# A gate stage's norm sums moved to TensorE, its column pools made trees, and its steps reordered

### What does this kernel compute?

```python
def _zpool(x, axis):
    return jnp.stack([jnp.mean(x, axis=axis), jnp.max(x, axis=axis)], axis=1)
# L0 gate: x is (64, 512, 7, 7), float32
def _L0_conv_ref(x, conv_w, conv_b, bn_w, bn_b, bn_rm, bn_rv):
    g_hw = _gate(_zpool(x, 1), conv_w, conv_b, bn_w, bn_b, bn_rm, bn_rv, 0)   # pools over channels
    g_ch = _gate(_zpool(x, 3), conv_w, conv_b, bn_w, bn_b, bn_rm, bn_rv, 1)   # pools over the row's 7 values
    g_cw = _gate(_zpool(x, 2), conv_w, conv_b, bn_w, bn_b, bn_rm, bn_rv, 2)   # pools over the column's 7 values
    gate = (g_hw[:, None, :, :] + g_ch[:, :, :, None] + g_cw[:, :, None, :]) * (1.0 / 3.0)
    return x * gate
...
def quantize_to_mxfp4(w, block_size=BLOCK_SIZE):
    K, N = w.shape
    wb = w.reshape(K // block_size, block_size, N)
    amax = jnp.max(jnp.abs(wb), axis=1, keepdims=True)
    exp = jnp.floor(jnp.log2(jnp.maximum(amax, 1e-30))) - 2.0
    scales = jnp.exp2(exp)
    x = wb / scales
    idx = jnp.digitize(jnp.abs(x), FP4_MIDS)
    q = jnp.sign(x) * FP4_GRID[idx]
    return (q, scales)
...
def _ln_c(v, eps=1e-06):
    m = jnp.mean(v, axis=1, keepdims=True)
    s = jnp.var(v, axis=1, keepdims=True)
    return (v - m) / jnp.sqrt(s + eps)
...
x = x + _L0_conv_ref(_ln_c(x), ...)          # the gate stage
t = _to_tokens(x)
t = t + _L0_ffn_ref(_ln_t(t), ...)           # feed-forward with the quantised weights
x = _from_tokens(t, x)
x = x + _L1_conv_ref(_ln_c(x), ...)          # recurrence over the image's columns
t = _to_tokens(x)
t = t + _L1_ffn_ref(_ln_t(t), ...)           # mixture of experts
return _from_tokens(t, x)
```

### Which lines change?

The sums of a norm chunk over the four channel tiles are accumulated by TensorE from four matmuls (mean) or four per group of 98 positions (variance), and GpSimd's additions for these chunks are dropped. On VectorE a quarter's first normalisation, its channel maximum and the second chunk's centring stand ahead of the codes of the first weight piece. The two column reductions become four elementwise operations each, whose intermediate results lie in `gate`. All four channel tiles of the first gate addition are on VectorE, none on GpSimd. ScalarE writes the column gate with the column index innermost, as the second gate addition reads it. A quantised piece takes nine counted steps instead of eleven: the scale is the power of two itself, in bfloat16, and the thresholds are divided by four. In TensorE's order the channel means move ahead of the first turned-back piece. The later stages keep GpSimd's sums, with their counts shifted.

```diff
     gbias = small("gbias", [P, 3], F32)
     gtmp = small("gtmp", [P, 3], F32)
-    amax = small("amax", [P, NBLK], F32)
-    pow2 = small("pow2", [P, NBLK], F32)
+    amax = small("amax", [P, NBLK], BF16)
     scl = small("scl", [P, RING, NBLK], BF16)
-    inv = small("inv", [P, NBLK], BF16)
+    inv = small("inv", [P, NBLK], F32)
...
 
     def ln_total(pool_eng, n, src):
 
         pool_eng.wait_ge(var_ready, n + 1)
         nc.gpsimd.tensor_tensor(SQ[:, 0:2, :], src(0, 2), src(2, 4), ALU.add).then_inc(halved, 1)
-        pool_eng.wait_ge(halved, n * 2 + 1)
+        pool_eng.wait_ge(halved, (n - N_SUMS) * 2 + 1)
         nc.gpsimd.tensor_tensor(SQ[:, 0, :], SQ[:, 0, :], SQ[:, 1, :], ALU.add).then_inc(totalled, 1)
 
     def ln_mean(pe, n, b=0):
...
         pe.wait_ge(normed, n + 1)
-        pe.wait_ge(totalled, n + 1)
+        pe.wait_ge(totalled, n + 1 - N_SUMS)
         nc.tensor.matmul(banks[b][:, 0:TC], mean_w[:], SQ[:, 0, :], start=True, stop=True).then_inc(mean_ready, 1)
+
+    def ln_mean_direct(pe, n, src):
+
+        pe.wait_ge(normed, n + 1)
+        for ct in range(CT):
+            mm = nc.tensor.matmul(banks[0][:, 0:TC], mean_w[:], src(ct), start=ct == 0, stop=ct == CT - 1)
+        mm.then_inc(mean_ready, 1)
+
+    def ln_var_direct(pe, n):
+        pe.wait_ge(squared, n + 1)
+        for i in range(NT):
+            for ct in range(CT):
+                mm = nc.tensor.matmul(banks[0][0:TT, VAR + i:VAR + i + 1], SQ[:, ct, i * TT:(i + 1) * TT], mean_w[:, 0:1],
+                                      start=ct == 0, stop=ct == CT - 1)
+        mm.then_inc(var_ready, 1)
 
     def ln_centre(dve, n, src, b=0):
         dve.wait_ge(mean_ready, n + 1)
...
 
-    QSTEPS = 11
+    QSTEPS = 9
 
     def quant_largest(dve, q, u):
 
...
 
-        one.did(nc.vector.tensor_scalar(pow2[:].bitcast(U32), amax[:].bitcast(U32), 0x7F800000, None, ALU.bitwise_and))
+        one.did(nc.vector.tensor_scalar(scl[:, u % RING, :].bitcast(U16), amax[:].bitcast(U16), 0x7F80, None, ALU.bitwise_and))
         one.wait()
-        one.did(nc.vector.tensor_scalar(scl[:, u % RING, :], pow2[:], 0.25, None, ALU.mult))
-        one.wait()
-        one.did(nc.vector.reciprocal(pow2[:], pow2[:]))
-        one.wait()
-        one.did(nc.vector.tensor_scalar(inv[:], pow2[:], 4.0, None, ALU.mult))
+        one.did(nc.vector.reciprocal(inv[:], scl[:, u % RING, :]))
         one.wait()
         one.did(nc.vector.tensor_tensor(blocks, blocks, view(inv, 0, [1, NBLK], [0, 32]), ALU.mult))
 
     def quant_codes(dve, q, u):
 
         i = q * QP + u
-        one = Steps(dve, "quant_step", i * QSTEPS + 7)
+        one = Steps(dve, "quant_step", i * QSTEPS + 5)
         y = codes[u % RING]
         blocks = y[:].rearrange("p (a b) -> p a b", b=32)
         bits = [t[:].bitcast(U16) for t in (y, mag, low)]
...
         one.wait()
-        nc.vector.tensor_scalar(low[:], mag[:], 1.75, 2.25, ALU.min, ALU.add)
+        nc.vector.tensor_scalar(low[:], mag[:], 0.4375, 0.5625, ALU.min, ALU.add)
         nc.vector.tensor_scalar(bits[0], bits[0], 0x8000, None, ALU.bitwise_and)
-        one.did(nc.vector.tensor_scalar(mag[:], mag[:], 2.0, 1.25, ALU.max, ALU.mult))
+        one.did(nc.vector.tensor_scalar(mag[:], mag[:], 0.5, 1.25, ALU.max, ALU.mult))
         one.wait()
         nc.vector.tensor_scalar(bits[2], bits[2], 0xFFE0, None, ALU.bitwise_and)
         one.did(nc.vector.tensor_scalar(bits[1], bits[1], 0xFFC0, None, ALU.bitwise_and))
         one.wait()
         one.did(nc.vector.tensor_tensor(low[:], low[:], mag[:], ALU.add))
         one.wait()
-        nc.vector.tensor_scalar(mag[:], low[:], 10.0, 4.0, ALU.min, ALU.subtract).then_inc(magnitude_coded, 1)
+        nc.vector.tensor_scalar(mag[:], low[:], 2.5, 1.0, ALU.min, ALU.subtract).then_inc(magnitude_coded, 1)
         dve.wait_ge(magnitude_coded, i + 1)
         nc.vector.tensor_tensor(bits[0], bits[0], bits[1], ALU.bitwise_or).then_inc(signed, 1)
 
...
             turn_piece(pe, q, 1)
-            ln_var(pe, n)
+            ln_var_direct(pe, n)
             turn_taps(q, 0)
             ln_spread(pe, n)
-            ln_mean(pe, n + 1)
+            pe.wait_ge(x_loaded, q * 64 + 64)
+            ln_mean_direct(pe, n + 1, lambda ct: X[:, ct, ds(q * QT + TC, TC)])
+            channel_means(q, 0)
             turn_back(pe, q, 0)
             turn_piece(pe, q, 2)
-            channel_means(q, 0)
             turn_max(q, 0)
-            ln_var(pe, n + 1)
+            ln_var_direct(pe, n + 1)
             ln_spread(pe, n + 1)
             turn_back(pe, q, 1)
             turn_piece(pe, q, 3)
...
             pe.wait_ge(hw_relu, n + 2)
-            ln_mean(pe, n + 2)
+            if last:
+                pe.wait_ge(x1_ready, 1)
+                ln_mean_direct(pe, n + 2, lambda ct: X[:, ct, 0:TC])
+            else:
+                pe.wait_ge(x_loaded, q * 64 + 128)
+                ln_mean_direct(pe, n + 2, lambda ct: X[:, ct, ds(q * QT + QT, TC)])
             plane_tiles(q, 1, 1)
             plane_halo(q, 0)
             turn_back(pe, q, 2)
...
+                ln_var_direct(pe, nb(0))
             turn_back(pe, q, 3)
             turn_taps(q, 3)
             if last:
                 ln_spread(pe, nb(0))
 
-        ln_mean(pe, 0)
+        pe.wait_ge(x_first, 64)
+        ln_mean_direct(pe, 0, lambda ct: X[:, ct, 0:TC])
         turn_piece(pe, 0, 0)
         quarters(pe, quarter)
 
...
@@ -849,51 +866,19 @@
             one.wait()
             nc.gpsimd.tensor_tensor(dst, dst, pairs[2], ALU.add).then_inc(pooled[0], 1)
 
-        def total(q):
-            if isinstance(q, int) and q == 0:
-                pool_eng.wait_ge(x_first, 64)
-            else:
-                pool_eng.wait_ge(x_loaded, q * 64 + 64)
-            ln_total(pool_eng, q * 2, lambda a, b: X[:, a:b, ds(q * QT, TC)])
-
-        def second_total(q):
-            ln_total(pool_eng, q * 2 + 1, lambda a, b: X[:, a:b, ds(q * QT + TC, TC)])
-
         def quarter(q, last):
             n = q * 2
-            ln_sqtotal(pool_eng, n + 1)
             quant_scaled(pool_eng, nc.gpsimd, q, 1)
             pool_eng.wait_ge(normed, normed_by(n + 1))
             pool_eng.wait_ge(edges_cleared, 16)
             row_sums(q)
-            if last:
-                pool_eng.wait_ge(x1_ready, 1)
-                ln_total(pool_eng, nb(0), xtiles(0))
-            else:
-                total(q + 1)
             quant_scaled(pool_eng, nc.gpsimd, q, 2)
-            if last:
-                quant_scaled(pool_eng, nc.gpsimd, q, 3)
-                ln_sqtotal(pool_eng, n + 2)
-            pool_eng.wait_ge(hw_gate, n + 2)
-            pool_eng.wait_ge(plane_gate, n + 1)
-            pool_eng.wait_ge(pooled[0], n + 1)
-            for ct in range(POOL_TILES):
-                done = first_plane_gate(nc.gpsimd, ct)
-            done.then_inc(gate_pair, 1)
-            if not last:
-                quant_scaled(pool_eng, nc.gpsimd, q, 3)
-                ln_sqtotal(pool_eng, n + 2)
-                second_total(q + 1)
+            quant_scaled(pool_eng, nc.gpsimd, q, 3)
             xq = X[:, :, ds(q * QT, QT)]
             pool_eng.wait_ge(gated, q + 1)
             nc.gpsimd.tensor_tensor(xq, xq, gate[:], ALU.add).then_inc(x1_ready, 1)
             pool_eng.wait_ge(x1_ready, q + 1)
 
-        total(0)
-        ln_sqtotal(pool_eng, 0)
-        pool_eng.wait_ge(x_loaded, 64)
-        second_total(0)
         quarters(pool_eng, quarter)
 
     def gate_scalar(act):
...
             act.wait_ge(plane_conv, q * 2 + plane + 1)
-            dst = G[:, plane, :]
+            dst = G[:, 0, :] if plane == 0 else view(G, H * CT * QB, [1, W], [W, CT * QB])
             nc.scalar.activation(dst, banks[2 - plane][:, 0:H * CT * QB], ACT.Relu, bias=gbias[:, plane + 1:plane + 2],
                                  scale=gscale[:, plane + 1:plane + 2]).then_inc(plane_relu, 1)
             act.wait_ge(plane_relu, q * 2 + plane + 3)
...
             dve.wait_ge(pooled[0], q * 2 + 1)
-            for ct in range(POOL_TILES, CT):
+            for ct in range(CT):
                 done = first_plane_gate(nc.vector, ct)
             one.did(done)
 
         def second():
-            g1 = view(G, H * CT * QB, [1, CT * QB], [0, H], [CT * QB, W])
+            g1 = view(G, H * CT * QB, [W, CT * QB], [0, H], [1, W])
             g = view(gate, 0, [HW, CT * QB], [W, H], [1, W])
-            dve.wait_ge(gate_pair, q + 1)
             dve.wait_ge(plane_gate, q * 2 + 2)
             one.wait()
             one.did(nc.vector.tensor_tensor(g, g, g1, ALU.add))
...
             v = view(XN, 0, [HW, CT * QB], [W, H], [1, W]) if plane == 0 else view(XN, 0, [HW, CT * QB], [1, W], [W, H])
             dst = view(pool, (2 * kind + plane) * PN, [1, CT * QB], [SLOTS * QB, H])
             nc.vector.tensor_reduce(dst, v, AX.X, ALU.max if kind else ALU.add).then_inc(pooled[kind], 1)
+
+        def column_pools(q, kind):
+
+            op = ALU.max if kind else ALU.add
+
+            def rows(h, *more):
```

(31 more changed lines are left out.)

### What does the profiler show before the change?

One profiled execution on the slowest core, in us unless ns is written; L12 is line 12 of the kernel. 1 busy time (PEld: TensorE's weight loads), 2 busy tenths in 40 slices (PEclk: granted clock), 3 DMA queues, 4 the chain that ended last, 5 costly groups with the idle time before them and its releaser, 6 DMA issues.

```text
span 1898.0 us, 25836 instructions
## 1 busy us (share of the span) xinstructions
PE 1648.8 (87%) x9178; PEld 1582.1 (83%) x9178; DVE 1327.3 (70%) x1792; ACT 455.6 (24%) x710; POOL 438.9 (23%) x290
## 2 busy tenths in 40 slices
PE   3837566789999999677869989999999999999995
PEld 3635445689999999677768989999999999999995
DVE  6999999777777776799986776664544545454453
ACT  2223121223333332243332322321111111101110
POOL 3444444222222221454462322200000000000000
PEclk9857575899999999788878888899999999999998
DMA  7332230000000000100000000012010002110699
GB/s 176 86 86 89 53 109 13 27 1 1 0 0 0 0 0 1 56 17 18 0 1 15 20 18 17 34 40 73 22 44 22 25 20 95 39 35 32 56 111 60
DMA packets 110793, 71.63 MB, mean 38 GB/s; under 512 B 74212, under 2 KB 102806, under 8 KB 110486
## 3 DMA queue, kind: packets, MB, share of 16 engines
q1 hardware_dynamic: 105943, 70.87, 17.7%
q10 hardware_dynamic: 4800, 0.09, 0.2%
HBM read 56.70 MB, written 16.19 MB: 38 GB/s over the span
## 4 chain that ended last, share of the span: by engine, by line
PE 64%; DVE 24%; issue 8%; ACT 1%; POOL 1%; DVEq 0%; ACTq 0%; POOLq 0%
PE bank L1440 32%; PE bank L1112 9%; PE bank L1102 9%; PE bank L1528 4%; PE bank L1265 3%; DVE S L1351 2%; PE bank L1481 2%; DVE curh L341 2%; DVE pool L993 2%; DVE gate L967 1%; DVE D L274 1%; PE bank L731 1%; DVE hh L1629 1%; DVE SQ L330 1%; DVE codes L578 1%
## 5 line engine op out<-in xcount | busy, mean ns | idle before, releaser
L1440 PE MATMUL bank<-xhi,kwl 128*128 (+1 forms) x1024 | 349.5, 341 | 0.0
L1440 PE MATMUL bank<-xlo,kwh 128*128 (+1 forms) x1024 | 348.6, 340 | 0.0
L1440 PE MATMUL bank<-xhi,kwh 128*128 (+1 forms) x1024 | 348.3, 340 | 0.2 <-DVEq L1882 0.2
L1823 DVE TENSOR_TENSOR prod<-sgk,bank 128x392 f32<-128x392 f32 x128 | 72.0, 562 | 267.5 <-ACT sgk L1808 267.5
L1440 PEld LDWEIGHTS bank<-xhi,kwh 128*128 128x128 f32 x1024 | 192.7, 188 | 0.5 <-issue 0.5
L1440 PEld LDWEIGHTS bank<-xlo,kwh 128*128 128x128 f32 x1024 | 192.5, 188 | 0.0
L1440 PEld LDWEIGHTS bank<-xhi,kwl 128*128 128x128 f32 x1024 | 192.2, 188 | 0.0
L1808 ACT ACTIVATE sgk<-bank 128x392 f32<-128x392 f32 x128 | 63.8, 498 | 531.6 <-PE bank L1782 288.9
L1112 PE MATMUL bank<-HH,wq 128*128 128x392 f32 x512 | 184.7, 361 | 7.4 <-DVE HL L1177 7.4
L1102 PE MATMUL bank<-XH,wq 128*128 128x392 f32 x512 | 172.2, 344 | 3.1 <-DVE XH L978 3.1
L1112 PE MATMUL bank<-HL,wq 128*128 128x392 f32 x512 | 174.4, 341 | 0.0
(11 more groups left out here) (206 smaller groups left out, 3564.8 us busy)
## 6 DMA issues: line engine op xcount, KB each, us to landing
cwraw<-in_L_conv_conv_w SPq DMA_DIRECT2D x16, 576.0 KB, 3.9
kraw<-in_L_ffn_w_gate SPq DMA_DIRECT2D x16, 512.0 KB, 3.6
kraw<-in_L_ffn_w_up SPq DMA_DIRECT2D x16, 512.0 KB, 4.6
y_d<-XC SPq DMA_DIRECT2D x8, 784.0 KB, 3.9
fin<-y_d SPq DMA_DIRECT2D x8, 784.0 KB, 8.3
out<-fin SPq DMA_DIRECT2D x32, 196.0 KB, 12.3
X<-in_x SPq DMA_DIRECT2D x12, 392.0 KB, 6.4
raw<-in_L_ffn_up_kernel SPq DMA_DIRECT2D x8, 512.0 KB, 5.5
```

Of the source, the lines that this page charges most:

```text
L1440: mm = nc.tensor.matmul(dst, w(t), v(t), start=t == 0 and k == 0, stop=t == n - 1 and k == 2)
L1823: nc.vector.tensor_tensor(prod[:, f, :], sgk[:, f, :], banks[2 + f][:, 0:TC], ALU.mult).then_inc(k_prod, 1)
```

### How fast was the old version?

| what | value |
|---|---|
| time, median of three (lowest to highest) | 1899.2 us (1898.26 to 1900.58) |
| span of the profiled execution | 1898.0 us |
| TensorE busy | 1648.8 us (87%) |
| VectorE busy | 1327.3 us (70%) |
| ScalarE busy | 455.6 us (24%) |
| GpSimd busy | 438.9 us (23%) |
| steady quarter of the gate stage, VectorE busy | 85.64 us of 88.60 us |

### What did the forecast say?

The prediction took VectorE to bound the gate stage: about 16.5 us saved per quarter, about half returned as TensorE waits, net 8 us, 32 in four quarters, plus 3 in the feed-forward's start: 1899 - 35 = 1864 us, range 1850 to 1878.

### Did it help?

The edit saved 2.3% of the run time.

The changed kernel takes 1856.2 us (median of four, 1850.64 to 1858.45) against 1899.89 us for the kernel before beside it: ratio 0.9766, interval 0.9753 to 0.9779, 44 us less. The forecast was 1864 us, in a range of 1850 to 1878.

What follows compares the result with a forecast made beforehand.

Steps and rivals of the forecast that it cites:

- The hold: Gate stage: a 6.9 us min/add of the codes seems held by GpSimd's 6.8 us addition into X; some 6.5 us return.
- Column pools: Gate stage, VectorE: two column reductions of 5.7 us each become trees of 3.5 us each, saving 4.5 us per quarter.
- the gate addition: Gate stage, VectorE: the strided gate addition falls from 7.1 to about 4.1 us, saving 3 us per quarter.
- Quantisation's small steps: Gate stage, VectorE: fewer quantisation steps save about 1.7 us per quarter.
- The two further parts of the first gate addition: Gate stage, VectorE: two more first-plane quarters cost 2.1 us per quarter.
- the dropped GpSimd sums: Gate stage: dropping GpSimd's sums takes about 3 us per quarter off VectorE.
- The waits for TensorE: Gate stage: about half of the roughly 16.5 us per quarter comes back as VectorE waiting for TensorE.
- TensorE's longer run up to the first gate addition: Gate stage: TensorE's dense run from the channel means to the first plane gate grows by 2 us per quarter.
- the direct variance: Gate stage, TensorE: costs half of the 5.5 us channel means, about 4 us more; 2 us of it show per quarter.
- Four equal quarters: Gate stage: each of four quarters gains 8 us net, 32 us in all.
- The feed-forward's start: Where the last gates stand in the feed-forward's start: 3 us more gained.
- The way to the other side: Gate stage: 16 us of added TensorE matmuls per quarter on the path against 14 returned; about 1907 us, chance slower 0.03.

### Why was the prediction right, and where its steps were off?

**The main cause.** VectorE bounds the first three quarters of the gate stage, and the change takes its busy time in a quarter from 85.6 to 66.0 us while its idle time grows only from 3 us to between 7.5 and 10.6. With VectorE's own work alone changed (column trees, gate operand as read, fewer quantisation steps) the kernel took 1878.5 us: half of the 44 us. The other half is VectorE no longer being held by GpSimd: normalisation ahead of quantisation and norm sums on TensorE together brought 1878.5 to 1856.2 us. Singly the new order gave 9 us (1869.4) and the moved sums cost 7 (1885.4); each needs the other.

**The hold, right.** The forecast took one min/add of 6.9 us for an instruction held up by GpSimd's 6.8 us addition into X, and counted 6.5 us for it. With that addition cut to a quarter and nothing else changed, the min/add took 1.95 us and the kernel 1880.7 us. In the changed kernel each of the four takes 0.43 us, and the normalisation and the maximum that stand under the addition instead keep their 1.8 and 2.8 us. The Trainium skill, "SBUF — State Buffer", section "SBUF: two separate sides", calls the port pair that VectorE and GpSimd share an exclusive lock, taken by whichever instruction starts first: any GpSimd one, or a VectorE one in a 2-port mode or, against a GpSimd instruction that reads SBUF, with two inputs in SBUF. Which mode the min/add runs in no row shows. For the most part the runs agree: the min/add beside the addition ends with it, tree steps with two SBUF inputs go from 0.63 to 2.15 us beside a sum, and a normalisation that reads PSUM keeps its 1.79 us. One case stays open, as a tree's first step with two SBUF inputs was recorded 0.16 us after a sum's start and kept its 1.55 us, while the sum took 3.40 us.

**The own work, nearly right in sum.** Column pools were to save 4.5 us a quarter and saved 3.8 (11.5 to 7.7 us); the gate addition was to save 3 and saved 3.7. Quantisation's small steps were to save 1.7 and fell from 7.7 to 3.4 us; part of their length was also GpSimd's (one of them took 0.17 us with GpSimd idle and 1.21 us beside one of its sums). The two further parts of the first gate addition were to cost 2.1 and cost 1.8. The term that was sized too small is the one for the dropped GpSimd sums, 3 us: with only the sums put back VectorE's busy time in a quarter is 73.8 instead of 66.0 us, 7.9 us more. The terms overlap, so they don't add up one by one. In all the forecast put 16.5 us per quarter off VectorE, and it was 19.7. What it took for stride and for reductions was partly holding. With the new gate layout put alone into the kernel before, the addition took 5.1 us, not 3.4, and the kernel gained 11 us; with the column trees alone it gained 6 us.

**The waits for TensorE: three as forecast, one absent.** The forecast gave back 8.5 us per quarter, and the idle time of VectorE grew by 7.1, 4.6 and 7.6 us in the first three. The spread of the deviations cost its 2.1 us and the mean of four pieces 2.5 to 3.1 us, as forecast. The 2 us for TensorE's longer run up to the first gate addition came in three quarters of four, as waits of 1.9, 2.3 and 1.9 us (that they are TensorE's is read from the times, as the profile names no releaser). In the second quarter there was none: there the second chunk's channel means (16 matmuls, 32 records) took 2.93 us at the upper clock level, and 5.49 us at the lower in the other three. The 2 us for the direct variance hardly showed. VectorE waited 8.4 us for deviations in the whole stage, 4.0 of them at its start and 4.0 at its end, where 5.2 us had been waited before. The forecast's price for it was worked out unevenly, as half of the channel means' 5.5 us and as about 4 us more: it has as many matmuls as the channel means and took 5.4 us at the lower level, where the variance of sums from GpSimd took 1.4 to 1.5. So the 4 us were right and the half was not.

**Four equal quarters, wrong.** The step that failed is the multiplication: the forecast took 8 us net in each of four quarters, 32 in all. The three periods between the first normalisations of the four quarters gained 12.5, 15.1 and 12.4 us, 40 together; the start gained 2.5. From its first normalisation to the end of the stage the last quarter took 69.15 us instead of 66.50. Most of that is a shift, as its 4.3 us of codes now stand behind that normalisation. But only some 2 us are gained in the rest of it, because this quarter ends on TensorE: from the second normalisation on it took 44.1 us instead of 46.5, and in these 44.1 us TensorE is busy for 42.5, VectorE for 35.3. It also has no next codes that the addition could have held. So too little in three quarters and too much in the fourth came out as 40 for 32. That the total landed 8 us from the measured time is in part luck: these two errors go against each other.

**The feed-forward's start, too large.** Forecast 3 us, measured 1.5. The gate addition there fell from 5.85 to 3.42 us, but behind it the last addition into X still holds a subtraction of VectorE for 7.1 us.

**The way to the other side.** The forecast's rival had GpSimd's lock moving to other instructions and TensorE's added matmuls, 16 us a quarter, wholly on the path. It did not come in the changed kernel, whose quarters lose 4.6 to 7.6 us to waits. A kernel with the sums on TensorE but the codes ahead of the normalisation shows how near it is: its min/add is held for 6.9 us, VectorE waits 25.8 us for deviations in the stage, and it took 1885.4 us, 7 us more than the same order with the sums left on GpSimd.

### What carries over to other kernels?

Where two engines hold each other, look in the timeline for an instruction much longer than its sisters that ends with the other engine's; putting work beside it that isn't held can return the time, less the new waits. Here the held instruction gave back 6.5 us at each of three boundaries, a wait of 2.1 us for the spread came in, and the new order alone was worth 9 us in all. Moving sums from GpSimd to TensorE pays only if the freed engine has work to lay over the longer TensorE chain: here the same move was worth +7 us or -13 us, by the order around it. Count gains by stretch and ask of each what ends it last; a last pass of a loop often ends on another engine.

### What did the runs show of the hardware?

- The holding goes both ways. A GpSimd sum of 392 elements takes 1.04 us alone; beside the strided gate addition of the kernel before it took 6.14 us, and 4.07 us beside the contiguous one.
- Not all of VectorE is held. Beside GpSimd's 6.8 us addition a bfloat16 operation of one SBUF source waited to its end, while a float32 product with an operand in PSUM (1.79 us) and a float32 maximum over SBUF (2.83 us) kept their times. A float32 subtraction of two SBUF tiles took 7.1 us instead of 0.57. A float32 maximum of two SBUF operands (1344 elements) kept its 1.55 us beside a GpSimd sum of 784 elements, which took 3.40 us instead of 1.84.
- TensorE's matmuls of one column follow the clock: 16 of them (32 records) took 5.49 us where the granted clock was 0.50, and 2.85 us where it was 1.00.
